# Cross-attention over raw keys in two layouts, with 1/std applied to the scores and, in place, to the value rows

## What was changed

The kernel is rewritten around two copies of the raw context, both laid out on the host: `in_ctx_n` with keys on the partitions, for statistics and values, and `in_ctx_t` with the width on the partitions, for the scores. No normalised context is written any more.

- Keys: `raw_t` is split straight from SBUF, the high part by VectorE (`high_keys`) and the low part by GpSimd (`low_keys`). TensorE's 13 key transposes a batch go, as do ScalarE's copies of them.
- Queries: they are weighted with w1·w2/inv and centred (`weigh_queries`, `centre_queries`), so that the key's mean drops out of the product. The query's product with b2 is a scalar per query, `qb2`, used in `shift_by_top`.
- 1/std of the keys: it is turned into a row by VectorE, sent to DRAM and back by DMA as `r_all`, the same row on all 128 partitions, and multiplied into the scores in the same VectorE operation that finds the maximum. For the output, one VectorE operation a batch multiplies the 13 value tiles in place by 1/std (`scale_values`).
- The product with the values has the raw rows as the stationary side and 256 queries moving, 13 matmuls a batch in place of 26, and comes out transposed. Two more fp32 matmuls with a matrix made of w3 (`make_o`) turn it and remove the mean; `divide_o` divides by the sum and adds b3.
- GpSimd takes over the product with w4 (`weigh_o`) and the last addition (`final`). The loops are unrolled, `norm` and the fill-in matmuls `keep_clock_up` are gone, and the last batch no longer has its two query tiles finished one ahead of the other.

The core of the diff, from the queries and keys to the order of the steps on VectorE and TensorE:

```diff
--- before.py
+++ after.py
+SPAN = NW * WINDOW
+SC = SPAN + 2
+CUT = 2 * WINDOW + 2
+PARTS = ((0, CUT), (CUT, SC))
+PAIRS = -(-KT // 2)
...
-                    last = nc.gpsimd.tensor_scalar(norm[p][0:r, t, :], raw[p][0:r, t, :], neg_mean[p][0:r, t:t + 1],
-                                                   rstd[p][0:r, t:t + 1], ALU.add, ALU.mult)
...
+            def spread_rstd(n):
+                sp.wait_ge(rstd_turned, n)
+                if n >= 3:
+                    sp.wait_ge(r_in[n % 2], 16 * (turn(n, 2) - 1 - (1 - n % 2)))
+                for g in range(QUADS):
+                    sp.dma_start(scratch[n % 2].rearrange("(t g c) -> g t c", g=QUADS, c=RW)[g],
+                                 rstd_t[n % 2][g * RW:g * RW + KT, :]).then_inc(r_out[n % 2], 16)
+                sp.wait_ge(r_out[n % 2], 16 * QUADS * (turn(n, 2) - (1 - n % 2)))
+                if n >= 2:
+                    sp.wait_ge(top_done, QT * (n - 1))
+                sp.dma_start(r_all[n % 2][:, :], scratch[n % 2:n % 2 + 1, 0:SPAN].broadcast_to([P, SPAN])).then_inc(
+                    r_in[n % 2], 16)
...
+            def low_keys(n, part):
+                pool.wait_ge(k_high, n * 2 + part + 1)
+                if n >= 2:
+                    pool.wait_ge(scores_done, (n - 1) * QT)
+                lo, hi = PARTS[part]
+                nc.gpsimd.tensor_tensor(k_lo[n % 2][:, lo:hi], raw_t[n % 2][:, lo:hi], k_hi[n % 2][:, lo:hi].bitcast(f32),
+                                        ALU.subtract).then_inc(k_done, 1)
...
+            def weigh_o(n):
+                pool.wait_ge(o_done, n + 1)
+                if n == 0:
+                    pool.wait_ge(late_consts, 1)
+                if n >= 1:
+                    pool.wait_ge(x1_done, n)
+                nc.gpsimd.tensor_tensor(a4[:, :, :], o[:, :, :], both(w4_row), ALU.mult).then_inc(a4_done, 1)
...
+            def pv(n, j):
+                if j == 0 and n:
+                    pe.wait_ge(u_evac, n)
+                if j == 0 and n == 0:
+                    pe.wait_ge(r_first, 4)
+                if j == 0:
+                    pe.wait_ge(v_scaled, n + 1)
+                pe.wait_ge(p_evac, n * PAIRS + j + 1)
+                for i, tile in enumerate(tiles_of(j)):
                     r = rows(tile)
+                    last = nc.tensor.matmul(u_ps[:, 0:SQ], raw[n % RAWS][0:r, tile, :], pt[j][0:r, i, :],
                                             start=(tile == 0), stop=(tile == KT - 1))
                 last.then_inc(pv_done, 1)
...
+            def make_o(n):
+                pe.wait_ge(u_evac, n + 1)
+                if n == 0:
+                    pe.wait_ge(late_consts, 1)
+                    pe.wait_ge(r_first, 4)
+                else:
+                    pe.wait_ge(gate_done, n)
+                for t in range(QT):
+                    last = nc.tensor.matmul(o_ps[:, t * P:(t + 1) * P], u_t[:, t * P:(t + 1) * P], m_mat[:, :],
+                                            start=True, stop=True)
+                last.then_inc(o_made, 1)
...
+            def weigh_queries(n):
+                held = (n - 1) % RSTDS
+                if n == 0:
+                    dve.wait_ge(q_consts, 2)
+                dve.wait_ge(combined, n + 1)
+                for t in range(QT):
+                    nc.vector.scalar_tensor_tensor(t_nat[:, t, :], xq[n % XQS][:, t, :], neg_mean[held][:, t:t + 1],
+                                                   w_row[:, :], ALU.add, ALU.mult, accum_out=t_sum[:, t:t + 1])
+                for t in range(QT):
+                    last = nc.vector.scalar_tensor_tensor(g_nat[:, t, :], xq[n % XQS][:, t, :], neg_mean[held][:, t:t + 1],
+                                                          c_row[:, :], ALU.add, ALU.mult, accum_out=g_sum[:, t:t + 1])
+                last.then_inc(q_weighted, 1)
+            def centre_queries(n):
+                r = rstd[(n - 1) % RSTDS][:, KT:NS]
+                dve.wait_ge(q_weighted, n + 1)
+                nc.vector.scalar_tensor_tensor(centre[:, :], t_sum[:, :], -1.0 / D, r, ALU.mult, ALU.mult)
+                if n >= 2:
+                    dve.wait_ge(shift_done, QT * (n - 1))
+                for t in range(QT):
+                    last = nc.vector.tensor_scalar(qb2[n % 2][:, t:t + 1], g_sum[:, t:t + 1], r[:, t:t + 1], column(QCONST),
+                                                   ALU.mult, ALU.add)
+                last.then_inc(q_moments, 1)
+                dve.wait_ge(q_moments, n + 1)
+                if n:
+                    dve.wait_ge(z_transposed, n)
+                for t in range(QT):
+                    last = nc.vector.tensor_scalar(q_nat[:, t, :], t_nat[:, t, :], rstd[(n - 1) % RSTDS][:, KT + t:KT + t + 1],
+                                                   centre[:, t:t + 1], ALU.mult, ALU.add)
+                last.then_inc(q_centred, 1)
...
+            def high_keys(n, part):
+                dve.wait_ge(raw_t_in[n % 2][part], 16 * turn(n, 2))
+                if n >= 2:
+                    dve.wait_ge(scores_done, QT * (n - 1))
+                lo, hi = PARTS[part]
+                nc.vector.tensor_scalar(k_hi[n % 2][:, lo:hi], raw_t[n % 2][:, lo:hi], 1.0, None, ALU.mult).then_inc(k_high, 1)
...
+            def scale_values(n):
+                dve.wait_ge(combined, n + 2)
+                dve.wait_ge(k_stats_done, n + 1)
+                nc.vector.tensor_tensor(raw[n % RAWS][:, :, :], raw[n % RAWS][:, :, :],
+                                        rstd[n % RSTDS][:, 0:KT].unsqueeze(2).broadcast_to([P, KT, D]),
+                                        ALU.mult).then_inc(v_scaled, 1)
+            def turn_rstd(n):
+                dve.wait_ge(combined, n + 2)
+                if n >= 3:
+                    dve.wait_ge(r_out[n % 2], 16 * QUADS * (turn(n, 2) - 1 - (1 - n % 2)))
+                nc.vector.transpose(rstd_t[n % 2][:, :], rstd[n % RSTDS][:, :]).then_inc(rstd_turned, 1)
...
+            def maximum(n, t):
+                dve.wait_ge(scores_done, QT * n + t + 1)
+                if t == 0:
...
+                windows = s_ps[:, :].rearrange("p (w c) -> p w c", w=NW)[:, :, 0:WINDOW]
+                spread = r_all[n % 2][:, :].rearrange("p (w c) -> p w c", w=NW)
+                joined = scaled[t][:, :].rearrange("p (w c) -> p w c", w=NW)
+                nc.vector.tensor_tensor_reduce(joined, windows, spread, 1.0, LOWEST, ALU.mult, ALU.max,
+                                               top[:, t:t + 1]).then_inc(top_done, 1)
+            def shift_by_top(n, t):
+                dve.wait_ge(top_done, QT * n + t + 1)
+                q_b2 = qb2[n % 2][:, t:t + 1]
+                nc.vector.scalar_tensor_tensor(shift[:, t:t + 1], top[:, t:t + 1], q_b2, q_b2, ALU.add, ALU.subtract,
+                                               reverse1=True).then_inc(shift_done, 1)
...
+            def divide_o(n):
+                dve.wait_ge(o_made, n + 1)
...
+                for t in range(QT):
+                    last = nc.vector.scalar_tensor_tensor(o[:, t, :], o_ps[:, t * P:(t + 1) * P], inv_sums[n % SUMS][:, t:t + 1],
+                                                          b3_row[:, :], ALU.mult, ALU.add)
...
             def iteration(b):
...
+                do(weigh_queries, nxt)
+                do(centre_queries, nxt)
...
+                do(statistics, new, range(0, 5))
+                do(invert_sums, prev)
+                do(maximum, b, 0)
+                do(shift_by_top, b, 0)
...
+                do(divide_o, old)
+                do(variance_o, old)
+                do(high_keys, nxt, 0)
+                do(high_keys, nxt, 1)
+                do(turn_rstd, nxt)
+                do(split_queries, nxt)
+                do(add_residual, old)
+                do(variance_x1, old)
+                do(gated_value, older)
+                do(scale_values, b)
+                do(statistics, new, range(5, 9))
+                do(maximum, b, 1)
+                do(shift_by_top, b, 1)
                 do(normalise_x1, old)
+                do(statistics, new, range(9, KT))
+                do(x_statistics, far)
+                do(token_mix, old)
...
+    full = ctx[:, 0:KF * P].reshape(B, P, KF, D)
+    rest = _np.concatenate([ctx[:, KF * P:SK], ctx[:, 0:P - KR]], axis=1).reshape(B, P, 1, D)
+    natural = _np.ascontiguousarray(_np.concatenate([full, rest], axis=2))
+    turned = _np.ascontiguousarray(natural.transpose(0, 3, 2, 1).reshape(B, D, KT * P)[:, :, 0:SC])
+    x_tiles = _np.ascontiguousarray(x.reshape(B, QT, P, D).transpose(0, 2, 1, 3))
...
+    r = _run(nc, [laid], core_ids=[0])
+    return _np.ascontiguousarray(r.results[0]["out_x"].transpose(0, 2, 1, 3).reshape(B, SQ, D))
...
             def iteration(b):
...
                 do(scores, b, 0)
+                do(make_o, old)
+                do(pv, prev, 0)
+                do(transpose_probs, prev, 2)
+                do(pv, prev, 1)
+                do(transpose_probs, prev, 3)
```

(190 more changed lines are left out.)

1077 lines of the change are left out of this document (397 added, 680 removed).

## The computation

```python
# _layernorm(x, w, b) = (x - mean) * rsqrt(var + 1e-5) * w + b
q = _layernorm(_layernorm(x), ln1_w, ln1_b)
k = _layernorm(ctx_1024, ln2_w, ln2_b)
v = _layernorm(ctx_1024, ln3_w, ln3_b)
probs = softmax(einsum('bqd,bkd->bqk', q, k) / inv_scale_factor, axis=2)
x = x + tanh(g_xattn[0]) * _layernorm(einsum('bqk,bkd->bqd', probs, v), ln4_w, ln4_b)
y = _layernorm(x)
y_prev = concat([zeros, y[:, :-1]], axis=1)
r = sigmoid((mu_r * y + (1 - mu_r) * y_prev) @ W_r)
kk = square(relu((mu_k * y + (1 - mu_k) * y_prev) @ W_k))
out = x + tanh(g_ffn[0]) * (r * (kk @ W_v))
```

## The kernel as it stood

| | |
|---|---|
| time, median of 3 runs | 299.68 us (299.63 to 299.87) |
| span of the profiled execution | 297.2 us |
| TensorE (PE) busy | 278.1 us, 94% |
| VectorE (DVE) busy | 258.9 us, 87% |
| GpSimd (POOL) busy | 224.6 us, 76% |
| ScalarE (ACT) busy | 188.7 us, 64% |
| data moved | 20.08 MB, mean 68 GB/s |
| chain that ended last, by engine | PE 49%, POOL 25%, issue 12%, DVE 10% |

### Profiler output for the unedited kernel

How to read it: one execution, slowest core, us unless ns; L and a number is a source line. 1 busy time by engine, 2 the same in 40 slices (tenths; PEclk the granted TensorE clock), 3 DMA queues, 4 the chain that set the end, 5 groups by cost and what they waited for, 6 DMA issues and landing times.

```text
span 297.2 us, 7934 instructions
## 1 busy us (share of the span) xinstructions
PE 278.1 (94%) x2159; PEld 270.5 (91%) x2159; DVE 258.9 (87%) x828; ACT 188.7 (64%) x373; POOL 224.6 (76%) x464
## 2 busy tenths in 40 slices
PE   0678999999999999999999999999999999999995
PEld 0577999999999999999999999999999999999884
DVE  2887799999999999999999999999999998786852
ACT  1125767686676768686766767676866767676621
POOL 1558887978979797988889797989889797942330
PEclk9999999999999999999999999999999999999999
DMA  5650504031232314041332314040322300010000
GB/s 161 155 150 0 149 18 132 3 107 58 74 93 71 93 18 146 0 119 45 73 91 71 93 57 107 0 136 28 88 75 71 93 18 20 2 35 2 18 19 19
DMA packets 21471, 20.08 MB, mean 68 GB/s; under 512 B 2960, under 2 KB 17232, under 8 KB 21456
## 3 DMA queue, kind: packets, MB, share of 16 engines
q1 hardware_dynamic: 16384, 17.80, 21.6%
q10 hardware_dynamic: 5072, 2.10, 2.5%
HBM read 17.80 MB, written 2.10 MB: 67 GB/s over the span
## 4 chain that ended last, share of the span: by engine, by line
PE 49%; POOL 25%; issue 12%; DVE 10%; POOLq 1%; ACT 1%; SPq 0%; DVEq 0%
PE u_ps L497 16%; POOL norm L375 12%; PE t_ps L485 8%; POOL rstd L349 6%; PE s_ps L472 5%; PE s_ps L470 5%; PE s_ps L471 5%; PE s_ps L512 4%; DVE neg_s L868 2%; PE m_ps L537 2%; POOL rstd L357 2%; PE m_ps L541 1%; DVE k_lo L855 1%; POOL xb L388 1%; DVE x L924 1%
## 5 line engine op out<-in xcount | busy, mean ns | idle before, releaser
L375 POOL TENSOR_SCALAR norm<-raw,neg_mean,rstd 128x128 f32<-128x128 f32 (+1 forms) x200 | 105.7, 544 | 4.7 <-POOL rstd L349 4.1
L497 PE MATMUL u_ps<-norm,pt 128*128 128x128 f32 (+1 forms) x832 | 108.4, 276 | 0.0
L497 PEld LDWEIGHTS u_ps<-norm,pt 128*128 128x128 f32 (+1 forms) x832 | 100.3, 192 | 0.1
L653 ACT ACTIVATE pt<-t_ps 128x512 f32<-128x512 f32 (+1 forms) x128 | 64.2, 519 | 45.7 <-PE t_ps L485 44.7
L868 DVE TENSOR_SCALAR_CACHE_REDUCE neg_s<-s_ps 128x1604 f32<-128x1604 f32 x32 | 60.6, 1893 | 16.0 <-PE s_ps L472 15.9
L485 PE MATMUL t_ps<-ident,probs 128*128 128x128 f32 (+1 forms) x416 | 63.6, 273 | 0.5 <-ACT pt L653 0.5
L662 ACT ACTIVATE probs<-neg_s,neg_max 128x1601 f32<-128x1601 f32 x32 | 52.2, 1630 | 5.4 <-DVE neg_s L868 4.6
L789 DVE BATCH_NORM_STATS2 stats<-raw 128x6 f32<-128x128 f32 (+1 forms) x208 | 48.9, 277 | 5.3 <-DMA raw<-in_ctx 5.2
L485 PEld LDWEIGHTS t_ps<-ident,probs 128*128 128x128 f32 (+1 forms) x416 | 49.3, 141 | 2.1 <-ACT pt L653 1.0
L470 PE MATMUL s_ps<-k_hi,q_hi 128*128 128x402 f32 x128 | 47.1, 368 | 1.4 <-DVE neg_s L868 1.0
L472 PE MATMUL s_ps<-k_hi,q_lo 128*128 128x402 f32 x128 | 44.2, 345 | 0.0
(11 more groups left out here) (84 smaller groups left out, 353.4 us busy)
## 6 DMA issues: line engine op xcount, KB each, us to landing
raw<-in_ctx SPq DMA_DIRECT2D x15, 512.0 KB, 3.6
raw<-in_ctx SPq DMA_DIRECT2D x18, 256.0 KB, 3.5
xq<-in_x SPq DMA_DIRECT2D x16, 128.0 KB, 3.0
xres<-in_x SPq DMA_DIRECT2D x16, 128.0 KB, 2.7
out_x<-result ACTq DMA_DIRECT2D x16, 128.0 KB, 3.1
raw<-in_ctx SPq DMA_DIRECT2D x16, 32.5 KB
raw<-in_ctx SPq DMA_DIRECT2D x16, 1.5 KB
w_raw<-in_L_ffn_W_r SPq DMA_DIRECT2D x1, 64.0 KB, 3.7
```

The source lines that it names most:

```text
L375: last = nc.gpsimd.tensor_scalar(norm[p][0:r, t, :], raw[p][0:r, t, :], neg_mean[p][0:r, t:t + 1], rstd[p][0:r, t:t + 1], ALU.add, ALU.mult)
L497: last = nc.tensor.matmul(u_ps[:, 0:D], pt[g][0:r, j * P:(j + 1) * P], norm[c.parity][0:r, tile, :], start=(tile == 0), stop=(tile == KT - 1))
L653: nc.scalar.activation(pt[g][0:r, 0:n], bank[0:r, 0:n], ACT.Copy).then_inc(p_evac, 1)
```

## A guess before measuring

The prediction took VectorE to bound the changed kernel at 17.9 us a batch, 1.5 more than before; sixteen batches add 24 us, with start and drain about equal less a few us, giving 321 us, range 302 to 343.

## On the chip

| | before | changed |
|---|---|---|
| time, median | 299.77 us (299.63 to 300.02) | 396.4 us (393.36 to 396.76) |
| ratio | 1 | 1.32 (95% interval 1.3155 to 1.3245) |
| span of the profiled execution | 297.2 us | 394.9 us |
| granted TensorE clock in it, mean | 0.998 | 0.877 |

A forecast was written before the change was run, and what follows sets the result against it.

The forecast's parts named there:

- VectorE becomes the bound, and the kernel gets slower: Steady part: VectorE passes TensorE at an estimated 17.9 us a batch, 1.5 more than before; chance of slower 0.80.
- 16.4 us of work: VectorE's work a batch after the change: 5.0 us go out, 5.5 to 6 us come in.
- 1 us of gaps between dependent steps: VectorE's list: many new steps follow on their own predecessor, about 1 us a batch together.
- 0.7 us of waiting for ScalarE's copy of y: End of VectorE's list: the token mix waits for a copy ScalarE makes only after the second exponential, some 0.7 us.
- in-place scaling: New VectorE work: scaling 1664 elements takes 1.8 us, at the rate of 1893 ns for 1604 elements.
- the high keys: New VectorE work in each batch: forming the high keys takes 1.0 us.
- dividing and small vectors: New VectorE work in each batch: dividing and small vector operations take 0.9 us together.
- The old batch: Kernel before, steady part: the same key transposes come back after 16.31 us, with TensorE the bound.
- TensorE needs some 15.3 us: TensorE, each batch: 1.43 us of key transposes go, 0.44 us of output passes come, leaving about 15.3 us.
- Operations cost what the rows of before say: VectorE's list: operations priced from the earlier profile's rows, such as the maximum staying at about 1.9 us.
- Start and drain about equal, less a few us: Both ends of the kernel: taken as about equal to before, less a few us for simpler loading.

## Review

### Why the prediction was right on the side and wrong on the size

The change made the kernel slower, 299.8 to 396.4 us, because it took the batch from TensorE, which had been busy 99% of the time, and laid it on VectorE's in-order list, and because VectorE was then held up by GpSimd's operations and by a TensorE whose clock fell. In the steady part a batch went from 16.50 to 21.80 us. The runs divide the difference of 5.3 us into three parts of nearly equal size. Fill-in matmuls are products that nobody reads, put on TensorE before the transposition of y to keep it busy while it waits:

| what | a batch | shown by |
|---|---|---|
| VectorE's own longer list and its gaps | 16.50 to 18.08 us, +1.6 | the changed kernel with GpSimd's low keys cut to 64 columns a part and 8 fill-in matmuls: 344.4 us |
| VectorE held up by GpSimd, once its low keys are whole | 18.08 to 20.03 us, +1.95 | full low keys, 16 fill-in matmuls: 378.8 us |
| TensorE's fallen clock | 20.03 to 21.80 us, +1.8 | the changed kernel as it is: 396.4 us |

In the first two of these runs the steady part has a granted clock of 1.00 and VectorE never waits for scores there, so the eight matmuls between them should not matter; that was not tried by itself. The three add up to 5.3 us x 15 = 79.5 us, and the part from the first to the last scores grew by 79.2 us. The remaining 18.5 us lie at the two ends.

**"VectorE becomes the bound, and the kernel gets slower": right, with luck in the sum.** With the two disturbances taken out, VectorE's cycle was 18.08 us, where the prediction put 17.9. But it added this up from 16.4 us of work, 1 us of gaps between dependent steps and 0.7 us of waiting for ScalarE's copy of y, while in that run VectorE was busy 17.35 us a batch and idle only 0.73, of which 0.38 was the wait for the copy. Two errors of about 1 us cancelled. The large new operations were priced well: the in-place scaling was put at 1.8 us and took 1.88 (the rate of the old maximum, from which it was said to come, gives 1.96), the high keys at 1.0 and took 1.1. The small ones were not: dividing and small vectors were put at 0.9 us and came to about 1.8, with 0.60 for dividing the output, 0.45 for the scalar of b2, 0.43 for the shift and 0.36 for two more. In all VectorE's work grew by 1.8 us a batch, from 15.6 to 17.35, where the prediction had 1.0. The old batch, too, was read off the last two batches as 16.31 us; the steady one was 16.50. When the scaling was cut to one tile of 13, 37 us came back.

**"TensorE needs some 15.3 us": right, and the wrong thing was concluded from it.** Its own work is 15.1 us a batch, from a run with the low keys cut short and 16 fill-in matmuls, which kept it busy all the time (18.67 us, 3.57 of them fill). The prediction took an engine with spare time as one that costs nothing. But the spare time came in one piece: TensorE's list has the transposition of y before the last two value products, and y waits for VectorE's second maximum. TensorE stood idle for 4.2 us, then ran 6.5 us at a granted clock of 0.54, and the next scores came 1.2 to 2.7 us too late for VectorE. Transposing y later, behind the 1.3 us of work that was ready, gave only 7 us: 3.0 us of idle time stayed, and the slow stretch then fell on the scores, 0.34 us a matmul instead of 0.18. Filling the idle time without changing the order gave a clock of 1.00 in the steady part, 1.77 us a batch and 17.6 us in all; at the end of the kernel the fill itself cost about 7 us. The Trainium skill, "TensorE: Matmul & The Clock Gate", section "What's actually happening", says that an idle TensorE goes to half its clock and that activity brings the full clock back; the trace agrees, with 0.54 behind the idle stretch and 1.00 in the window after.

**"Operations cost what the rows of before say": the step that failed first.** The prediction took the VectorE operations that stayed at their old means and gave GpSimd's low keys, new beside them, no term at all. They were off the path by order, not by effect, and what they cost was 1.95 us a batch. While GpSimd subtracts the first of its two parts, 804 columns, in 2.0 us, VectorE's residual addition stands still: 2.28 us for a pair that takes 0.6 us alone. The operation that forms the exponential's shift took 0.56 us in place of 0.22 beside GpSimd's last addition (0.72 us), which the low keys ahead of it had pushed there. With the low keys cut short on GpSimd the residual addition fell to 370 ns a piece and the kernel to 350.3 us. The sharper proof leaves nothing out: with the low keys moved to VectorE, which gives it 1.98 us a batch more to do, a batch took 21.65 us, no longer than the 21.80 of the changed kernel, and the whole 388.2 us. The stall had cost as much as the work. The Trainium skill, "SBUF — State Buffer", section "SBUF: two separate sides", describes this: VectorE, when it reads two inputs from SBUF, and GpSimd share a pair of ports, and whichever starts first keeps it for its whole instruction. The trace agrees, in both directions: GpSimd's root for y, 0.70 us when undisturbed, took 2.30 us beside VectorE's 1.88 us scaling. VectorE's maximum, which has the scores from PSUM and one input from SBUF, took its usual 1.8 us beside the second part of the low keys.

**"Start and drain about equal, less a few us": wrong by 18.5 us and more.** The first scores came at 24.2 us instead of 18.2, and the time from the start of the last window of scores to the end was 36.9 us instead of 24.4. The old kernel finished its last batch's two query tiles one ahead of the other and kept TensorE fed in the drain; the new one does neither, and its clock falls to 0.78 in the last 35 us. How the 12.5 us divide between these two was not tried, and what made the start longer by 6.0 us stays open too.

The parts are not independent. Cutting a 1.88 us operation to 0.28 gave 2.5 us a batch, because whatever lets y come earlier also shortens the idle time that lowers the clock. The order of the table (clock first, then GpSimd) is one way to divide; from the other side, cutting the low keys short alone brought 3.0 us a batch, and the clock's part behind them was 0.7.

### What to carry to other kernels

When a change lifts the bound off TensorE, look at where in its in-order list the new idle time will gather, and what the work behind it costs at half clock; a fill-in product or a later place for the waiting step belongs to the change, and the fill must be shorter than the gap, in the last batches too, where it can stand in the chain. Before work is given to GpSimd, look at which VectorE operations with two SBUF inputs will run beside it: two microseconds on an engine with room can be two microseconds on the engine without. Prices read from rows hold only for operations that meet the same neighbours as in those rows.

### What the runs showed of the hardware that was not expected

- A GpSimd subtraction of 128x804 (2.0 us) stretched a VectorE operation on 128x128 from 0.35 to as much as 2.03 us; a GpSimd addition of 128x256 (0.72 us) stretched one on 128x1 from 0.22 to 0.55.
- The same subtraction takes 1.98 us (median) on GpSimd and 0.99 on VectorE: what GpSimd's two parts and the addition behind them cost VectorE by standing beside it, 2.0 us a batch, was as much as doing the subtractions there.
- The stretch at half clock is not tied to a kind of work: with y transposed later, it slowed the first seven or eight of the twelve score matmuls.
